# Convolved attention: PSUM banks dealt by use, POOL's powers and ACT's copies in other places

## The chip, the cores and the metric

One NeuronCore of a Trainium2 chip runs the whole program. The metric is the device time of one execution in microseconds; the median of several is given, and one execution is recorded by the hardware profiler.

## What is computed

A batch of 32 sequences of 256 tokens by 256 features passes through cross attention, two layers of local attention with a feed-forward part, a causal attention whose score maps are convolved, and a gated feed-forward part, each added to the residual after a layer norm. The change lies in the convolved attention (16 heads of 16 features, a 3x3 kernel for each sequence and head):

```python
q = (x @ Wq).reshape(B, T, H, hd).transpose(0, 2, 1, 3)
k = (x @ Wk).reshape(B, T, H, hd).transpose(0, 2, 1, 3)
v = (x @ Wv).reshape(B, T, H, hd).transpose(0, 2, 1, 3)
attn = jnp.einsum('bhqd,bhkd->bhqk', q, k) * scale
...
mask = causal_mask[None, None]
attn0 = jnp.where(mask, 0.0, attn).reshape(1, B * H, T, T)
attn = lax.conv_general_dilated(attn0, kernels, window_strides=(1, 1), padding=((K1 // 2, K1 // 2), (K2 // 2, K2 // 2)), feature_group_count=B * H, dimension_numbers=('NCHW', 'OIHW', 'NCHW')).reshape(B, H, T, T)
attn = jnp.where(mask, -jnp.inf, attn)
p = jax.nn.softmax(attn, axis=-1)
out = jnp.einsum('bhqk,bhkd->bhqd', p, v)
out = out.transpose(0, 2, 1, 3).reshape(B, T, D)
return out @ proj_W + proj_b
```

## The kernel before

The program is written engine by engine: each engine has its own block with its own loop over 16 steps of two sequences, and every hand-over between engines is a semaphore that the code names. Nothing reorders: an engine runs its instructions in the order of its code and stands at each wait. POOL is GpSimd, ACT is ScalarE, DVE is VectorE, PE is TensorE.

In a step the convolved attention handles 32 heads (two sequences of 16), numbered 0 to 31 here. Each engine loops over turns `u`; what follows is what it does in turn `u`.

- PE, from turn -4: in even turns the scores of heads u+4 and u+5 (`s3`, L709); the convolution of head u+1 as two banks of matmuls of shifted scores against banded kernels, first `c3m` (called m below, L724), then `c3o` (called o, L724, with the mask added by L728); the transposes of the probabilities of head u-1 (`t3`, L735); in even turns the outputs of heads u-4 and u-3 (L749). Five pieces for the first sequence stand between: its head outputs to tokens (`zk`, L697) at turn 20, features 7 (L453) at turn 22, two projected tiles (`p3`, L470) at turn 25, features 8 (L453) at turn 30.
- ACT: two copies of half of m of head u+1 (`third`, L943 and L944), the exponentials of head u (L834), and the copy of the transposed head u-2 to SBUF (`turned`, L842; "turned copy"). `features` (L823) copies half of the inserted features, `heads_out` (L935) the outputs of eight heads.
- DVE: adds third and m of head u+1 (L1413, ends `pq`), masks the scores of heads u+4 and u+5 into SBUF in even turns (L1402, ends `s0`), adds o and takes the minimum (L1423, ends `e3`). `tokens_out` (L1188) divides the head outputs, `add_conv` (L1386) adds the projected tiles to x and ends `x3`; then follow the moments of the next layer norm.
- POOL: three sums and differences of shifted scores of head u (L1546, L1547), and `scale`, the power that turns a variance into a reciprocal deviation (L1502; for the next step's input L1552).

PSUM has eight banks. `take(key, read, ring)` deals them: ring 0 turns through banks 0 to 5 (`RING = 6`), ring 1 through 6 and 7. Before PE writes a bank that it has dealt earlier in the step, it waits for the semaphore of that bank's last reader (`pe.wait_ge` in `take`, L435). All the uses above but the outputs (L749) share ring 0, in the order in which they are taken, so which reader a use waits for follows from that order.

Of the kernel before, what the change touches and what calls it, by code (L numbers as in the profile page):

```python
# [42 lines left out]
RING = 6  # L43
# [26 lines left out]
def bass_cross_local_conv_mix_kernel(nc, a, out):  # L70

    with ExitStack() as ctx:
# [294 lines left out]
        def _(pe):  # L367
# [58 lines left out]
            with pe.Fori(0, ITERS) as it:  # L426
                turn, readers = [0, 0], {}

                def take(key, read, ring=0):


                    b = turn[0] % RING if ring == 0 else RING + turn[1] % (8 - RING)
# [11 lines left out]
                def to_features(n, src, bb):  # L444

                    for m in range(KD):
                        b = take(("fT", n, m, bb), ((feat_a, feat_v)[m], feat_at(n, bb)))
# [13 lines left out]
                def to_tokens(key, reader, w, n=D, shift=False, src=None, col=0):  # L461

                    t = key[-1]
                    b = take(key, reader)
# [225 lines left out]
                def heads_to_tokens(bb):  # L690

                    for i2 in range(2):
                        b = take(("zk", bb, i2), (tok_ready, tok_at(7, 2 * bb + i2)))
# [6 lines left out]
                for u in range(-AHEAD, len(CONV) + 3):  # L700
                    if u % 2 == 0 and u + AHEAD < len(CONV):

                        pair = [(u + AHEAD + i, CONV[u + AHEAD + i][1], take(("s3", u + AHEAD + i), (s0_ready, u + AHEAD + i))) for i in range(2)]
# [10 lines left out]
                    if 0 <= u + 1 < len(CONV):  # L714
# [3 lines left out]
                        for part, read in enumerate((pq_ready, e3_ready)):  # L718
                            w = ("c3m", "c3o")[part]
                            b = take((w, u + 1), (read, u + 1))  # L720
# [9 lines left out]
                    if 1 <= u <= len(CONV):  # L730
                        b = take(("t3", u - 1), (pt3_ready, u - 1))
# [22 lines left out]
                    if u == H + 4:  # L754
                        heads_to_tokens(0)
                    if u == H + 6:
                        to_features(7, xn, 0)
                    if u == H + 9:
                        features_in(7, 0)
                        for t in range(2):  # L760
                            to_tokens(("p3", t), (x3_ready, 0), W["L1_xattn_proj_W"])
                    if u == H + 14:
                        to_features(8, xn, 0)
# [26 lines left out]
        def _(act):  # L790
# [19 lines left out]
            with act.Fori(0, ITERS) as it:  # L810
# [136 lines left out]
                for u in range(len(CONV) + 2):  # L947
                    if u + 1 < len(CONV):
# [3 lines left out]
                    if u >= 2:  # L952
                        turned(u - 2, ("t3", u - 2), P, pt3_ready)
                    if u % 8 == 3 and u > 8:
                        heads_out((u - 11) // 8)
                    if u == H + 7:
                        features(7, 0)
                    if u == H + 16:
# [35 lines left out]
        def _(dve):  # L994
# [138 lines left out]
            with dve.Fori(0, ITERS) as it:  # L1133
# [270 lines left out]
                for u in range(-AHEAD, len(CONV)):  # L1404
# [30 lines left out]
                    if u == H + 7:  # L1435
                        features(7, 0)
                    if u == H + 10:
# [4 lines left out]
                    if u == H + 5:  # L1442
                        tokens_out(0)
                features(8, 0)
# [33 lines left out]
        def _(pool):  # L1478
# [18 lines left out]
            with pool.Fori(0, ITERS) as it:  # L1497
# [40 lines left out]
                for u in range(len(CONV)):  # L1538
# [11 lines left out]
                    if u == H // 2 + 3:  # L1550
                        pool.wait_ge(x0_var, due(x0_var, it + 1, 0))
                        g.tensor_tensor(rstd[:], rstd[:], half[:, 0:NT], ALU.pow).then_inc(x0_rstd, 1)  # L1552
                    if u == H + 12:
                        scale(5, 0)
# [152 lines left out]
```

## Time and profile before

| | us |
|---|---|
| median of 3 runs | 7328.47 |
| lowest, highest | 7327.27, 7329.04 |
| profiled execution | 7323.5 |
| its span, first to last instruction | 7321.6 |
| PE, DVE, ACT, POOL busy in the span | 6422.9, 4154.9, 3187.2, 2243.8 |

In the timeline a row is a group of instructions of one line that follow each other: its start, its length, the engine, the line, what it writes and reads, how many. In brackets stand the idle time ahead of it and who ended it. PEld is the weight load of PE, beside the matmuls. PEclk is the granted share of TensorE's clock.

### The profile page before, as it was taken

The page shows a single profiled execution, that of the slowest core. Times are in us where ns is not written, and L with a number is a line of the kernel's source. Part 1 is how long each engine was busy: PE and PEld are TensorE (multiplying, and loading weights), DVE is VectorE, ACT ScalarE, POOL GpSimd, SP SyncE. Part 2 cuts the span into 40 slices and gives each one's busy share as a digit, 9 for nine tenths or more (in the row PEclk, how much of TensorE's full clock was granted, in tenths as well). Part 3 has the DMA queues.
Part 4 walks back from the last instruction along what each step waited for, and adds up shares of the span by engine and source line. Part 5 has one row for each costly group of instructions (what it writes and reads, how often), then busy time and mean ns, then how long its engine had stood idle before and what let it go on. Part 6 is the DMA issues. An engine that isn't in the chain of part 4 may idle for free.

```text
span 7321.6 us, 118379 instructions
## 1 busy us (share of the span) xinstructions
PE 6422.9 (88%) x38174; PEld 4994.1 (68%) x38430; DVE 4154.9 (57%) x11007; ACT 3187.2 (44%) x8480; POOL 2243.8 (31%) x2723
## 2 busy tenths in 40 slices
PE   6699898988989899898989989898898989989898
PEld 3477676766767677676766767677676766767677
DVE  4455556556555555556556555555656556555555
ACT  1244445344353444445354344444445354353444
POOL 0124233142323324233142423314232242423314
PEclk7799999999999999999999999999999999999999
DMA  3001010010100101010010101101010010101101
GB/s 109 7 7 43 7 37 19 7 49 1 48 7 24 31 7 43 7 39 17 8 47 1 49 7 26 30 7 46 4 39 17 9 46 1 49 7 26 30 7 45
DMA packets 313108, 184.20 MB, mean 25 GB/s; under 512 B 15252, under 2 KB 310164, under 8 KB 312468
## 3 DMA queue, kind: packets, MB, share of 16 engines
q1 hardware_dynamic: 312468, 176.08, 9.2%
q8 instruction: 351, 5.75, 0.3%
q14 instruction: 289, 2.37, 0.1%
HBM read 165.52 MB, written 10.52 MB: 24 GB/s over the span
## 4 chain that ended last, share of the span: by engine, by line
PE 40%; issue 39%; DVE 10%; POOL 7%; ACT 3%; POOLq 0%; DVEq 0%; ACTq 0%; DMA 0%; SPq 0%; another core or an unknown queue 0%
PE bank L724 11%; PE bank L470 4%; PE bank L481 4%; PE bank L709 3%; POOL e_cols L1511 2%; PE bank L735 2%; PE bank L673 2%; PE bank L749 2%; DVE h_cols L1282 2%; PE bank L645 2%; PE bank L592 2%; PE bank L624 1%; DVE ss L1269 1%; DVE o_cols L1291 1%; POOL o_cols L1546 1%
## 5 line engine op out<-in xcount | busy, mean ns | idle before, releaser
L724 PEld LDWEIGHTS bank<-qk_cols,o_cols 128*128 128x128 f32 x8192 | 1016.5, 202 | 250.4 <-issue 171.5
L724 PE MATMUL bank<-qk_cols,o_cols 128*128 128x129 f32 x8192 | 1108.8, 291 | 78.9 <-ACT e_cols L842 44.0
L834 ACT ACTIVATE e_cols<-e_cols,mx 128x256 f32<-128x256 f32 (+1 forms) x2048 | 859.3, 477 | 239.9 <-DVE mx L1196 227.8
L1502 POOL TENSOR_TENSOR rstd<-rstd,half 128x2 f32<-128x2 f32 x160 | 112.2, 701 | 2474.2 <-DVE rstd L1148 2474.2
L1546 POOL TENSOR_TENSOR o_cols<-h_cols 128x256 f32<-128x256 f32 x1024 | 614.5, 622 | 695.3 <-DVE h_cols L1402 618.6
L1413 DVE TENSOR_TENSOR e_cols<-bank,third 128x512 f32<-128x512 f32 x512 | 354.1, 692 | 808.2 <-ACT third L944 807.9
L1526 POOL TENSOR_TENSOR h_cols<-h_cols,rotl 128x256 f32<-128x256 f32 x512 | 545.4, 1085 | 801.0 <-DVE h_cols L1282 801.0
L470 PE MATMUL bank<-w_qkv,F 128*128 128x512 f32 x1536 | 685.2, 596 | 36.9 <-DVE h_cols L1282 25.8
L943 ACT COPY third<-bank 128x256 f32<-128x256 f32 x512 | 190.5, 372 | 1130.2 <-PE bank L724 1129.9
L481 PE MATMUL bank<-F,w_w 128*128 128x256 f32 x2816 | 621.0, 379 | 23.4 <-DVE F L1181 23.4
L842 ACT COPY e_cols<-bank 128x512 f32<-128x512 f32 (+1 forms) x1024 | 588.8, 577 | 112.7 <-PE bank L631 107.0
L481 PEld LDWEIGHTS bank<-F,w_w 128*128 128x128 f32 x2816 | 527.4, 189 | 102.3 <-ACT F L825 30.0
L1547 POOL TENSOR_TENSOR o_cols<-h_cols 128x512 f32<-128x512 f32 x512 | 574.7, 1122 | 0.0
L470 PEld LDWEIGHTS bank<-w_qkv,F 128*128 128x128 f32 x1536 | 283.3, 190 | 374.2 <-issue 290.8
L1196 DVE TENSOR_REDUCE mx<-e_cols 128x4 f32<-128x308 f32 (+2 forms) x640 | 384.8, 601 | 22.0
L836 ACT ACTIVATE e_cols<-e_cols,mx 128x77 f32<-128x77 f32 x1024 | 354.1, 348 | 93.4 <-DVE mx L1196 92.4
L1423 DVE CUSTOM_DVE_ANT_0 e_cols<-e_cols,bank 128x256 f32<-128x256 f32 x1024 | 388.3, 416 | 7.7 <-DVE e_cols L1413 7.7
L645 PE MATMUL bank<-V,e_cols 128*128 128x65 f32 x3072 | 392.0, 271 | 0.0
L1402 DVE TENSOR_TENSOR h_cols<-bank,keepT 128x512 f32<-128x512 f32 x512 | 329.9, 682 | 91.5 <-PE bank L709 48.8
L645 PEld LDWEIGHTS bank<-V,e_cols 128*128 128x128 f32 x3072 | 376.7, 193 | 2.4
L735 PE MATMUL bank<-w_ident,e_cols 128*128 128x128 f32 x2048 | 316.2, 278 | 51.1 <-DVE x L1386 38.9
L1345 DVE SCALAR_TENSOR_TENSOR h_cols<-bank,w_b,h_cols 128x512 f32<-128x512 f32 x192 | 144.0, 750 | 375.5 <-PE bank L481 321.6
(233 smaller groups left out, 11702.3 us busy)
## 6 DMA issues: line engine op xcount, KB each, us to landing
qk_cols<-tap_rows SPq DMA_DIRECT2D x512, 260.0 KB, 3.3
xin<-in_x SPq DMA_DIRECT2D x17, 512.0 KB, 3.5
out<-y SPq DMA_DIRECT2D x16, 512.0 KB
w_qkv<-in_L_ffn_wqkv SPq DMA_DIRECT2D x2, 1536.0 KB, 9.3
w_w<-in_w1p SPq DMA_DIRECT2D x2, 1408.0 KB, 13.3
ctxT<-in_ctxT SPq DMA_DIRECT2D x16, 154.0 KB, 3.2
tap_rows<-F SPq DMA_DIRECT2D x4, 514.0 KB, 7.2
w_w<-in_w2p SPq DMA_DIRECT2D x2, 768.0 KB, 12.7
```

The costliest lines, as they stand in the source:

```text
L470: last = mm(b[:, 0:n], lhs, w[:, k, col:col + n], start=k == 0, stop=k == KD - 1)
L481: last = mm(b[:, bb * T:(bb + 1) * T], w[:, k, m * P:(m + 1) * P], rhs(k, bb), start=k == 0, stop=k == KD - 1)
L645: last = mm(zs[h // 4][:, (h % 4) * (HD2 + 1):(h % 4 + 1) * (HD2 + 1)], PT[:, (u - 1) % PR, blk * P:(blk + 1) * P], V2[:, kt, h, :], start ...
L724: last = mm(b[:, lo:lo + P + 1], S4[:, (u + 1) % DR, n, jt, :], band[:, (u + 1) % BR, n, jt:jt + P + 1][:, ::-1], start=j == 0 and jt == 0 ...
L735: last = tp(b[:, (jt * 2 + i2) * P:(jt * 2 + i2 + 1) * P], E[:, (u - 1) % ER, i2 * T + jt * P:i2 * T + (jt + 1) * P], ident[:])
L834: last = f(e, e, ACT.Exp, bias=mx[:, u % ER, g:g + 1], scale=sign)
L842: copy(PT[0:rows, u % PR, :], bank_of(key)[0:rows, :]).then_inc(probs_turned, 1)
L1196: v.tensor_reduce(m, e, AX_X, ALU.max, negate=True).then_inc(ready, 1)
L1423: last = v.tensor_tensor_reduce(e[:, i, :], e[:, i, :], bank_of(("c3o", n))[:, i * T:(i + 1) * T], 1.0, HUGE, ALU.add, ALU.min, mx[:, n % ...
L1526: last = g.tensor_tensor(b4[:, :, lo:lo + HD2 // 2], q4[:, :, hi:hi + HD2 // 2], wide(rotl[:, l, t % 2, 2 * i + 1, lo:lo + HD2 // 2], [P, ...
L1546: g.tensor_tensor(S4[:, u % DR, n], after, middle, op)
L1547: last = g.tensor_tensor(S4[:, u % DR, 0:4:3].rearrange("p e j q -> p j q e"), s[:, :, 0:T].rearrange("p j (q e) -> p j q e", e=2), s[:, : ...
```

## The change

Rings have fixed banks now. Ring 0 (banks 0 to 5) and ring 1 (6, 7) stay for the rest of the step. In the convolved attention scores have banks 0 and 1, products m and o have banks 2 to 4, transposes have bank 5. The five inserted pieces of the first sequence take the products' banks. PE's matmuls stand in the order they had. ACT makes the turned copy first in its turn. Features (7,0) are copied by ACT and DVE one turn earlier, features (8,0) by ACT at turn 30 instead of 32 and by DVE at turn 30 instead of behind its loop; `tokens_out(0)` and the projection's add come one turn earlier on DVE. POOL's power for the next step's input moves three turns back, and the power of the norm behind this attention to the end of its loop.

```diff
-RING = 6
+RINGS = ((0, 1, 2, 3, 4, 5), (6, 7), (0, 1), (2, 3, 4), (5,))
...
-                turn, readers = [0, 0], {}
+                turn, readers = [0] * len(RINGS), {}
...
-                    b = turn[0] % RING if ring == 0 else RING + turn[1] % (8 - RING)
+                    b = RINGS[ring][turn[ring] % len(RINGS[ring])]
...
-                        pair = [(u + AHEAD + i, CONV[u + AHEAD + i][1], take(("s3", u + AHEAD + i), (s0_ready, u + AHEAD + i))) for i in range(2)]
+                        pair = [(u + AHEAD + i, CONV[u + AHEAD + i][1], take(("s3", u + AHEAD + i), (s0_ready, u + AHEAD + i), ring=2)) for i in range(2)]
...
-                            b = take((w, u + 1), (read, u + 1))
+                            b = take((w, u + 1), (read, u + 1), ring=3)
...
-                        b = take(("t3", u - 1), (pt3_ready, u - 1))
+                        b = take(("t3", u - 1), (pt3_ready, u - 1), ring=4)
...
-                        heads_to_tokens(0)
+                        heads_to_tokens(0, ring=3)
...
-                        to_features(7, xn, 0)
+                        to_features(7, xn, 0, ring=3)
...
-                            to_tokens(("p3", t), (x3_ready, 0), W["L1_xattn_proj_W"])
+                            to_tokens(("p3", t), (x3_ready, 0), W["L1_xattn_proj_W"], ring=3)
...
-                        to_features(8, xn, 0)
+                        to_features(8, xn, 0, ring=3)
```

On ACT:

```diff
                 for u in range(len(CONV) + 2):
+                    if u >= 2:
+                        turned(u - 2, ("t3", u - 2), P, pt3_ready)
                     if u + 1 < len(CONV):
                         second_product(u + 1)
                     if u < len(CONV):
                         exponentials(u, u, 2, T, e3_ready, p3_ready, sign=-1.0)
-                    if u >= 2:
-                        turned(u - 2, ("t3", u - 2), P, pt3_ready)
...
-                    if u == H + 7:
+                    if u == H + 6:
                         features(7, 0)
-                    if u == H + 16:
+                    if u == H + 14:
                         features(8, 0)
```

On DVE:

```diff
-                    if u == H + 7:
+                    if u == H + 6:
                         features(7, 0)
-                    if u == H + 10:
+                    if u == H + 9:
                         add_conv(0)
                         moments(5, 0, halves_of(x))
                     if u == H + 13:
                         normalised(5, 0, whole_of(x), xn)
-                    if u == H + 5:
+                    if u == H + 14:
+                        features(8, 0)
+                    if u == H + 4:
                         tokens_out(0)
-                features(8, 0)
```

On POOL:

```diff
-                    if u == H // 2 + 3:
+                    if u == H // 2 + 6:
                         pool.wait_ge(x0_var, due(x0_var, it + 1, 0))
                         g.tensor_tensor(rstd[:], rstd[:], half[:, 0:NT], ALU.pow).then_inc(x0_rstd, 1)
-                    if u == H + 12:
-                        scale(5, 0)
+                scale(5, 0)
                 scale(5, 1)
```

ACT in an even stretch of turns, before, from one head's third-copies (`third`) to the turned copy (from `bank` to the 128x512 part of `e_cols`):

```order
L939 REGISTER_ALU
L941 REGISTER_ALU
L943 COPY third<-bank 128x256
L944 ACTIVATE third<-bank 128x256
L834 ACTIVATE e_cols<-e_cols,mx 128x256 x2
L842 COPY e_cols<-bank 128x512
```

and now:

```order
L841 REGISTER_ALU
L842 COPY e_cols<-bank 128x512
L939 REGISTER_ALU
L941 REGISTER_ALU
L943 COPY third<-bank 128x256
L944 ACTIVATE third<-bank 128x256
L834 ACTIVATE e_cols<-e_cols,mx 128x256 x2
```

The turned copy stood behind the exponentials of its turn and now stands ahead of the third-copies, with a register instruction for its wait.

ACT at the end of the stage, before, from the exponentials of head 31 to the copy of the last outputs (`y`); `F<-bank` is features (8,0):

```order
L830 REGISTER_ALU
L834 ACTIVATE e_cols<-e_cols,mx 128x256 x2
L841 REGISTER_ALU
L842 COPY e_cols<-bank 128x512
L841 REGISTER_ALU
L842 COPY e_cols<-bank 128x512
L823 COPY F<-bank 128x256
L842 COPY e_cols<-bank 128x512
L935 COPY y<-bank 128x2x2x128
```

and now:

```order
L820 REGISTER_ALU
L823 COPY F<-bank 128x256
L841 REGISTER_ALU
L842 COPY e_cols<-bank 128x512
L830 REGISTER_ALU
L834 ACTIVATE e_cols<-e_cols,mx 128x256 x2
L841 REGISTER_ALU
L842 COPY e_cols<-bank 128x512
L841 REGISTER_ALU
L842 COPY e_cols<-bank 128x512
L935 COPY y<-bank 128x2x2x128
```

The features stood ahead of the last turned copy, behind those of heads 29 and 30; now they stand ahead of the copies of heads 29, 30 and 31 and of the exponentials of head 31.

POOL around the power of the norm behind this attention (L1502 before, L1503 now), before, behind the products of head 28 (the two register instructions at the end are those of head 29):

```order
L1546 TENSOR_TENSOR o_cols<-h_cols 128x256 x2
L1547 TENSOR_TENSOR o_cols<-h_cols 128x256x2
L1500 REGISTER_ALU
L1502 TENSOR_TENSOR rstd<-rstd,half 128x2
L1540 REGISTER_ALU
L1542 REGISTER_ALU
```

and now, with the products of head 31:

```order
L1541 REGISTER_ALU
L1543 REGISTER_ALU
L1547 TENSOR_TENSOR o_cols<-h_cols 128x256 x2
L1548 TENSOR_TENSOR o_cols<-h_cols 128x256x2
L1501 REGISTER_ALU
L1503 TENSOR_TENSOR rstd<-rstd,half 128x2
```

The power stood between the products of heads 28 and 29 and now follows those of head 31, ahead of the second sequence's power.

## Rows read from the trace of the kernel before

**Rows 1.** Engines of the page: busy us (share of the span), instructions.

```profile
PE 6422.9 (88%) x38174; PEld 4994.1 (68%) x38430; DVE 4154.9 (57%) x11007; ACT 3187.2 (44%) x8480; POOL 2243.8 (31%) x2723
```

**Rows 2.** Who waited for whom, TensorE: us in total, times, longest us.

```profile
PE bank L724 <- ACT e_cols L842: 44.0, 32, 2.1
...
PE bank L735 <- DVE x L1386: 38.9, 16, 2.4
...
PE bank L709 <- DVE xn L1188: 26.3, 16, 1.6
...
PE bank L709 <- ACT F L823: 13.1, 16, 0.8
...
PE bank L709 <- issue: 12.1, 27, 0.5
```

**Rows 3.** Windows: start:end, length, busy us (count) of PE, PEld, DVE, ACT, POOL; PEclk.

```profile
1898.00:1903.00 5.00, 3.70 (x18) 3.52 (x21) 1.53 (x4) 0.66 (x2) 5.00 (x8) 0.66 0.00 0
2772.00:2783.00 11.00, 9.67 (x42) 8.54 (x44) 3.11 (x9) 2.11 (x6) 7.44 (x10) 0.53 0.09 24
1929.81:1959.04 29.23, 29.02 (x230) 23.08 (x233) 18.49 (x67) 15.92 (x42) 18.67 (x26) 1.00 0.29 75
2000.00:2016.00 16.00, 11.45 (x66) 8.49 (x66) 6.29 (x26) 3.78 (x11) 5.29 (x8) 0.79 0.17 45
```

**Rows 4.** Timeline (start, length, engine, line, operation) of PE, even pair.

```profile
1959.24 1.13 PE L709 MATMUL bank<-h_cols,qk_cols 32*128 32x256 f32 x8
...
1962.41 0.60 PE L735 MATMUL bank<-w_ident,e_cols 128*128 128x128 f32 x4
...
1966.02 0.60 PE L735 MATMUL bank<-w_ident,e_cols 128*128 128x128 f32 x4
1966.55 1.13 PE L709 MATMUL bank<-h_cols,qk_cols 32*128 32x256 f32 x8
```

**Rows 5.** Timeline of ACT in the same turns: first third-copy, turned copy.

```profile
1965.18 0.37 ACT L943 COPY third<-bank 128x256 f32<-128x256 f32 x1 [1.68 <-PE bank L724]
...
1966.53 0.58 ACT L842 COPY e_cols<-bank 128x512 f32<-128x512 f32 x1
```

**Rows 6.** Timeline of PE: turn 23, projection of turn 25, turns 26 and 28.

```profile
1988.87 1.95 PE L724 MATMUL bank<-qk_cols,o_cols 128*128 128x129 f32 x16
...
1999.50 1.89 PE L470 MATMUL bank<-w_L_xattn_proj_W,F 128*128 128x256 f32 x8
2001.33 1.13 PE L709 MATMUL bank<-h_cols,qk_cols 32*128 32x256 f32 x8
...
2015.85 1.95 PE L724 MATMUL bank<-qk_cols,o_cols 128*128 128x129 f32 x16
```

**Rows 7.** Timeline of DVE: its memset, the end of e3(23), the add.

```profile
1966.76 0.06 DVE L1421 MEMSET fence<- 1x1 f32 x1
...
1988.87 0.42 DVE L1423 CUSTOM_DVE_ANT_0 e_cols<-e_cols,bank 128x256 f32<-128x256 f32 x1
...
2008.45 0.75 DVE L1386 TENSOR_TENSOR x<-x,bank 128x256 f32<-128x256 f32 x2
```

**Rows 8.** Timeline of POOL: the power ahead of the products of head 29.

```profile
2010.71 0.71 POOL L1502 TENSOR_TENSOR rstd<-rstd,half 128x2 f32<-128x2 f32 x1 [11.70 <-DVE rstd L1148]
```

**Rows 9.** Timeline of PE, last turns: features, transposes, outputs.

```profile
2025.41 0.66 PE L453 MATMUL bank<-w_ident,xn 128*128 128x128 f32 x4
2025.90 1.21 PE L735 MATMUL bank<-w_ident,e_cols 128*128 128x128 f32 x8
2027.04 2.11 PE L749 MATMUL bank<-e_cols,h_cols 128*17 128x256 f32 x16
```

**Rows 10.** Timeline of ACT, last turns: the features copy.

```profile
2027.19 0.38 ACT L823 COPY F<-bank 128x256 f32<-128x256 f32 x1
```

**Rows 11.** Timeline of DVE and PE at the start of the stage.

```profile
1896.11 1.89 DVE L1402 TENSOR_TENSOR h_cols<-bank,keepT 128x512 f32<-128x512 f32 x3 [3.05 <-PE bank L709]
...
1899.15 3.40 PE L724 MATMUL bank<-qk_cols,o_cols 128*128 128x129 f32 x16 [2.18 <-POOL o_cols L1547]
```

More of the change, by code:

```diff
@@ L442, in seq, with to_features @@
                     return F[:, m, bb, 1:T + 1]
-                def to_features(n, src, bb):
+                def to_features(n, src, bb, ring=0):
                     for m in range(KD):
-                        b = take(("fT", n, m, bb), ((feat_a, feat_v)[m], feat_at(n, bb)))
+                        b = take(("fT", n, m, bb), ((feat_a, feat_v)[m], feat_at(n, bb)), ring)
                         for t in (2 * bb, 2 * bb + 1):
@@ L459, in features_in, with to_tokens @@
                     pe.wait_ge(feat_v, due(feat_v, it, feat_at(n, bb)))
-                def to_tokens(key, reader, w, n=D, shift=False, src=None, col=0):
+                def to_tokens(key, reader, w, n=D, shift=False, src=None, col=0, ring=0):
                     t = key[-1]
-                    b = take(key, reader)
+                    b = take(key, reader, ring)
                     for k in range(KD):
@@ L689, in _, with heads_to_tokens @@
                 pe.wait_ge(ones3_ready, due(ones3_ready, it, 0))
-                def heads_to_tokens(bb):
+                def heads_to_tokens(bb, ring=0):
                     for i2 in range(2):
-                        b = take(("zk", bb, i2), (tok_ready, tok_at(7, 2 * bb + i2)))
+                        b = take(("zk", bb, i2), (tok_ready, tok_at(7, 2 * bb + i2)), ring)
                         for q in range(4):
```

## The prediction, made before the change was run

> **What bounds the kernel now.** I read the page's table of engines first: TensorE is busy 88% of the span and no other engine over 57% [rows 1], so time is won where TensorE stands still or runs at its lower clock. Then the list of who waited for whom, TensorE's part, for the lines of the convolved attention [rows 2]: L724 (products) waits 44.0 us for ACT's turned copies, L735 (transposes) 38.9 us for DVE's add of the projection, L709 (scores) 26.3 us for DVE's head outputs and 13.1 us for ACT's features. There are sixteen steps, so that is 2.75, 2.43, 1.64 and 0.82 us in each. Every one is a wait for a bank, since scores use neither head outputs nor features. A fifth row, L709 behind "issue", is used at the end.
>
> Then the timeline of one step, the one whose scores start at 1894.98. In its even turns TensorE has no gap: two heads take 1966.55 - 1959.24 = 7.31 us [rows 4], and over four pairs it is busy 29.02 of 29.23 us at full clock [rows 3]. Nothing that frees a bank earlier can shorten these turns. The loss sits in three places. (1) L724's 2.75 us a step is one wait of 2.12 us at turn 26, the longest that rows 2 name, and 0.63 us at turn 3. (2) At turns 22 and 24 L709 waits the 1.64 and 0.82 us. (3) From 2001.33 to 2015.85, turns 26 and 27, TensorE does what it does elsewhere in 7.31 us, and takes 14.52 [rows 6]. Of the 7.21 us lost, 2.12 and 2.43 are waits of rows 2, and 2.66 is clock: 0.79 of full in that stretch [rows 3], which is the lower level (1.2 against 2.4 GHz) for some 6.7 of 16 us, after the waits.
>
> Why turn 26 stops: the bank that o27 (second product of head 27) takes was last used by a transposed head. ACT copies that only behind the third-copies of head 27, which wait for m27. So o27 is late, DVE's e3(27) too, and its add of the projection, which stands behind e3(27). The transposes of head 25 wait for that add, as they were dealt a bank that the projection had used. POOL stands 11.70 us in the same stretch at its power [rows 8]. Its products for head 29 are needed only at turn 28, so this hides behind the other stall and would show when that one goes.
>
> **The change, part by part.**
>
> *Even turns, new banks: nothing.* TensorE is the bound there, so I look for new waits alone. Scores of heads u+4 and u+5 need banks that DVE read two turns earlier; m of head n needs e3(n-2), o needs the add for n-1: all of an earlier turn. The transposes have one bank and need ACT's copy of the head before. That copy now comes first in ACT's turn, in the 1.68 us in which ACT waited for m [rows 5]. Transposes that start at 1962.41 [rows 4] are through at 1963.0; the copy takes 0.58 us [rows 5], so it ends by 1963.7, and the next transposes come at 1966.02 [rows 4]. Slack 2.3 us.
>
> *Turn 3:* m4 no longer follows a transposed head in its bank: 0.63 us saved.
>
> *Turns 20 to 25:* scores have banks of their own, so 1.64 and 0.82 us go. The five inserted pieces now take product banks, and products wait for the pieces' readers. I followed the ring of three: DVE now reads the head outputs in turn 20, where it stood idle, just before o22 wants the bank; ACT and DVE copy features (7,0) in turn 22, before o24 and m25 want theirs. One wait is new: two banks of features put m24 on the bank of o23, so it needs e3(23). That ends at 1988.87 + 0.42 = 1989.29 [rows 7], and m24 starts at 1988.87 [rows 6]; both move up together, so m24 waits 0.42 us.
>
> *Turns 26, 27:* o27 takes the bank of the first projected tile. The projection ends at 1999.50 + 1.89 = 2001.4 [rows 6], DVE's two adds of 0.38 us each [rows 7] at about 2001.9, and o27 is due at 2001.33 + 1.1 for scores and 1.0 for m27, 2003.4: 1.5 us of slack, and no turned copy in that ring. So the 7.21 us go, waits and clock. POOL's power for this norm moves behind its last products. Head 31 there needs o28, of turn 27; three operations and the power (0.71 us [rows 8]) later it is done, in turn 28, and DVE asks in turn 29. Left in its place it would stop POOL, then TensorE. The other power, three turns later, ends a POOL wait that delayed nobody: nothing.
>
> *Ramp:* two banks for scores, where four heads filled four. Heads 2 and 3 wait for DVE's masking of heads 0 and 1, which starts at 1896.11 and takes 1.89/3 = 0.63 us each [rows 11]. They start at about 1897.4, take 1.1 us, and end 0.6 us before the first product, which waits for POOL until 1899.15. Hidden; if not, up to 1 us.
>
> *Last turns, dearer.* ACT's features (8,0) move ahead of the last three turned copies, and wait there for two of four transposes that start at 2025.41 [rows 9], to about 2025.8. That copy (0.38 us, [rows 10]) ends at 2026.3, the turned copy of head 29 behind it (0.58) at 2026.85. The transposes of head 30, with one bank, need it and start at 2026.95, where now they start at 2025.90 [rows 9]. Those of head 31 then need the copy of head 30: 0.6 + 0.1 + 0.58 + 0.1 = 1.4 us later, 2028.35. The output products start at 2028.85, not at 2027.04 [rows 9]: 1.8 us dearer. Ends: 0.6 us if the features are no obstacle, 2.5 if a stretch at the lower clock comes on top. TensorE stands idle twice here for about 0.8 us.
>
> *Counters:* banks are used other numbers of times per step, so fewer waits share a register. ACT has 30 register instructions more in the program, DVE 12, TensorE as many as before, POOL 7 and SP 6 fewer. The trace prices none; the nearest row, DVE's one-element memset, is 0.06 us [rows 7]: at most 42 x 0.06 = 2.5 us a step, at least nothing. Twenty-three of ACT's stand at turned copies, most in its idle time: I take 0.3 us.
>
> *Sum of a step:* 0.63 + 1.64 + 0.82 + 7.21 = 10.30 saved; 0.42 + 1.8 + 0.3 = 2.52 lost; 7.78 net. Times 16: 124 us. The profiled execution took 7323.5 us, 1.9 over its span of 7321.6 and 5 below the median 7328.5 of the timed runs. I take the 124 off the median: **7204 us**.
>
> **Rivals.**
>
> *Clock, dearer.* The clock falls in this stage after idle stretches. At the ramp, behind the 2.18 us wait [rows 11], it is at the lower level for 3.4 us in the step shown (0.66 over 5 us) and for 10.3 us in another (0.53 over 11 us) [rows 3]. If the two new gaps of the last turns bring one stretch of 3.4 us, 1.7 us of work is lost, 27 in all: 7231. If every ramp becomes a long one too, 5 of 16 steps lose 3.4 us more: 7248. The Trainium skill ("TensorE: Matmul & The Clock Gate", section "A second HAM failure mode: psum-queue depth-cycling") speaks against this change here: cycling through PSUM banks can leave small idle times between groups of matmuls, and the clock then goes up and down. By that rule the narrower rings should cost clock in the even turns too; rows 3, with clock 1.00 and 0.21 us idle over four pairs, do not show it for the ring of six.
>
> *Clock, cheaper.* The long ramp is in 11 of 16 steps: L709's 27 waits behind "issue" [rows 2] are the 16 at the stage's start and 11 at turn 0, which stand only where the ramp is long. Spread over two shorter gaps, the ramp's idle might leave all of them short: 11 x 3.4 = 37 us, 7167.
>
> *The stall stays in part.* If DVE's add of turn 25 slips by over 1.5 us, o27 waits for it as the transposes do now, 2.4 us, and the clock falls again, 2.66: 5 of the 7.21 us stay, 7285.
>
> *Slower: the one bank of transposes.* If ACT got to the turned copy only behind its exponentials, as now, TensorE would wait in every turn: the copy ends at 1966.53 + 0.58 = 1967.1 [rows 5], the transposes are due at 1966.02, 1.1 us in each of 512 turns, 563 us: 7767. It decides once the copy slips by its 2.3 us, and the balance turns at 7.78/32 = 0.24 us a turn beyond that. Against it: ACT is idle just where the copy now stands [rows 5].
>
> **How the numbers follow.** Forecast 0.65 (7180 to 7230, from the bounds of the last turns and the counters); clock dearer 0.17 (7231 to 7250); clock cheaper 0.10 (7165 to 7180); stall in part 0.05 (7285); slower 0.03 (7767). The range 7165 to 7250 leaves out the last two and some of each clock case. Faster by over 0.2% (15 us, about what a measurement of this kernel can tell from no change): all but the slow case and a sliver, 0.96; within 0.2% 0.01; slower 0.03.
>
> **What would show it.** Right: L724 no longer waits for ACT's turned copies, L735 no longer for DVE's add, L709 no longer for head outputs or features; clock 1.00 from turn 5 to turn 30; the even pair still 7.31 us; L735 waits for turned copies some 0.8 us twice at the end of each step, and L724 0.4 us for DVE at turn 23. Wrong: a pair longer than 7.31 us, L735 waiting for a turned copy in every turn, or L724 waiting for DVE's add at turn 26.

## The result, and the profile of the changed kernel

The changed kernel takes **7195.44 us** (median of four runs, 7194.21 to 7199.42), the kernel before, in the same runs, 7327.87 us. The ratio is 0.9824, with a 95% interval from 0.9807 to 0.9841: 132 us less, where the prediction had 124 and 7204 us. The profiled execution took 7194.21 us and its span is 7192.4 us, 129.2 below the span of before. The page's table of engines, in the columns of [rows 1]:

```profile
PE 6414.6 (89%) x38430; PEld 4968.4 (69%) x38430; DVE 4166.1 (58%) x11007; ACT 3233.3 (45%) x8480; POOL 2247.7 (31%) x2723
```

The engines do what they did, in a shorter span. Where the 129 us went is in the list of who waited for whom, TensorE's part. These are all rows of the scores (L709), products (L724) and transposes (L735):

```profile
PE bank L735 <- ACT e_cols L842: 22.5, 32, 0.7
PE bank L709 <- DVE h_cols L1402: 21.5, 16, 1.3
...
PE bank L709 <- ACT h_cols L929: 10.6, 16, 0.7
PE bank L724 <- DVE mx L1423: 6.5, 16, 0.4
...
PE bank L724 <- issue: 4.4, 9, 0.5
```

Read against [rows 2]: the four waits that the prediction removes are gone (44.0, 38.9, 26.3 and 13.1 us). Others stand in their place. The transposes wait for ACT's turned copy, twice a step. The products wait 0.4 us for DVE once a step. The first scores of a stage wait 0.7 us for ACT's copy of the values (L929), where 0.5 us stood behind "issue" before. And the scores of heads 2 and 3 wait for DVE's masking (L1402) once a step; this one covers what was a wait of the first product for POOL [rows 11], which has left the list. Before, it stood there as

```profile
PE bank L724 <- POOL o_cols L1547: 34.9, 16, 2.2
```

In windows of the changed kernel (columns as in [rows 3]) there are, one under the other: four even pairs; turns 26 and 27, from the scores' start to the products of head 29; the start of a stage; its last turns.

```profile
1920.45:1949.68 29.23, 29.23 (x234) 23.08 (x234) 18.32 (x57) 16.66 (x43) 18.43 (x26) 1.00 0.29 74
1975.39:1982.61 7.22, 7.22 (x60) 5.85 (x60) 4.82 (x17) 3.31 (x9) 2.66 (x5) 1.00 0.31 79
1872.00:1883.00 11.00, 10.51 (x49) 8.78 (x48) 3.94 (x10) 2.11 (x6) 7.17 (x10) 0.54 0.10 26
1992.00:1998.00 6.00, 4.25 (x35) 2.14 (x31) 0.58 (x3) 3.47 (x8) 0.00 (x0) 1.00 0.00 0
```

Turns 26 and 27 take 7.22 us, all of it busy and at full clock, where [rows 6] had 14.52 us and [rows 3] a clock of 0.79. The even pairs are as they were. The start of the stage still runs at about half clock, and the last turns now have 1.75 us without a matmul in 6.00.

For the sum I took the starts of the products' matmuls out of each trace, and averaged each stretch over the sixteen steps (us; "m5" is the start of head 5's products; the start is that of the first scores; the last outputs count by the start of their last matmul; the last two rows are over the fifteen steps that have a next one):

```
stretch                 before   changed   difference
start to m0               4.18      4.27      +0.09
m0 to m5                 19.15     18.77      -0.38
m5 to m20                54.76     54.76       0
m20 to m26               26.05     23.99      -2.06
m26 to m29               18.91     11.58      -7.33
m29 to m31                6.05      6.05       0
m31 to the last outputs   6.87      8.23      +1.36
to the next step's start 302.79   303.15      +0.36
step                    438.68    430.73      -7.95
```

Sixteen times 7.95 is 127 us, the difference of the two spans but for 2 us.

### The profile page after: what moved, and what is told of

It reads as the page before. It is cut to its first block, busy times and chain, and to the rows that moved or that the text cites. A ratio compares the mean times of both kernels' runs of the same rounds, so it can differ in the third digit from the quotient of the medians.

```text
span 7192.4 us, 119042 instructions
## 1 busy us (share of the span) xinstructions
PE 6414.6 (89%) x38430; PEld 4968.4 (69%) x38430; DVE 4166.1 (58%) x11007; ACT 3233.3 (45%) x8480; POOL 2247.7 (31%) x2723
## 4 chain that ended last, share of the span: by engine, by line
PE 45%; issue 35%; DVE 11%; POOL 6%; ACT 3%; POOLq 0%; DVEq 0%; SPq 0%; ACTq 0%; DMA 0%
PE bank L724 13%; PE bank L470 5%; PE bank L481 5%; PE bank L709 4%; POOL e_cols L1512 2%; PE bank L735 2%; PE bank L673 2%; PE bank L749 2%; DVE h_cols L1282 2%; PE bank L645 2%; PE bank L592 2%; PE bank L624 2%; DVE ss L1269 1%; DVE o_cols L1291 1%; PE bank L728 1%
## 5 line engine op out<-in xcount | busy, mean ns | idle before, releaser
L724 PEld LDWEIGHTS bank<-qk_cols,o_cols 128*128 128x128 f32 x8192 | 996.0, 198 | 179.0 <-issue 178.4
L724 PE MATMUL bank<-qk_cols,o_cols 128*128 128x129 f32 x8192 | 1086.3, 287 | 10.9 <-DVE mx L1423 6.5
L1503 POOL TENSOR_TENSOR rstd<-rstd,half 128x2 f32<-128x2 f32 x160 | 112.0, 700 | 2311.7 <-DVE rstd L1148 2311.7
L470 PE MATMUL bank<-w_qkv,F 128*128 128x512 f32 x1536 | 686.5, 596 | 37.3 <-DVE h_cols L1282 26.3
L1423 DVE CUSTOM_DVE_ANT_0 e_cols<-e_cols,bank 128x256 f32<-128x256 f32 x1024 | 388.2, 416 | 11.3 <-DVE e_cols L1413 11.3
L1402 DVE TENSOR_TENSOR h_cols<-bank,keepT 128x512 f32<-128x512 f32 x512 | 327.7, 682 | 77.0 <-PE bank L709 77.0
L823 ACT COPY F<-bank 128x256 f32<-128x256 f32 x224 | 82.4, 368 | 610.3 <-PE bank L453 604.5
```

The source lines that it names most:

```text
L470: last = mm(b[:, 0:n], lhs, w[:, k, col:col + n], start=k == 0, stop=k == KD - 1)
L724: last = mm(b[:, lo:lo + P + 1], S4[:, (u + 1) % DR, n, jt, :], band[:, (u + 1) % BR, n, jt:jt + P + 1][:, ::-1], start=j == 0 and jt == 0 ...
L1423: last = v.tensor_tensor_reduce(e[:, i, :], e[:, i, :], bank_of(("c3o", n))[:, i * T:(i + 1) * T], 1.0, HUGE, ALU.add, ALU.min, mx[:, n % ...
```

## The experiments

The runs below were made on two chips. On one the kernel before takes 7304 and 7310 us in two series of runs, on the other 7317 us, so kernels are compared by their ratio to the kernel before, run between them. The changed kernel was not run there again; the version with POOL's power alone put back, at 0.9831, is what stands nearest to it. Microseconds worked out from ratios are for 7328 us; those of a step come from the stretches of the table above, taken from the one trace of each kernel. Every edit is against the changed kernel, where nothing else is said.

**ACT's turned copy behind the exponentials again** (banks as changed).

```
                 for u in range(len(CONV) + 2):
-                    if u >= 2:
-                        turned(u - 2, ("t3", u - 2), P, pt3_ready)
                     if u + 1 < len(CONV):
                         second_product(u + 1)
                     if u < len(CONV):
                         exponentials(...)
+                    if u >= 2:
+                        turned(u - 2, ("t3", u - 2), P, pt3_ready)
```

> The changed kernel with one part undone: ACT's turned copy stands behind the exponentials of its turn again, the rings stay. Theory (the copy's place is what makes one bank for the transposes possible): the copy then ends some 3.2 us after m starts, the transposes are due at 2.1 us, so TensorE waits 1.1 to 1.2 us in every one of 32 turns, 16 steps: 7195 + 560 to 615 = 7755 to 7810 us, more if the clock falls. Rival (the order on ACT does not matter, there is slack enough either way): 7195 us.

Measured: 7777.98 us, ratio 1.0649 (1.0628 to 1.0671). TensorE's longest row:

```profile
PE bank L735 <- ACT e_cols L842: 488.8, 496, 1.5
```

The transposes wait for ACT in 496 of 512 turns, 0.99 us each. Against the changed kernel it is 0.0825 x 7328 = 605 us, 1.18 us a turn, where the prediction's slower rival had 1.1. The waits are 489 of the 605 us; the clock from m5 to m30 is 1.00, as in the changed kernel. Of the two places of the copy, one bank for the transposes goes without these waits only with the copy first.

**The bank rule undone**: all uses deal from the shared ring of six, and the three edits of order stay.

```
                 def take(key, read, ring=0):
+                    ring = min(ring, 1) if ring < 2 else 0
```

> The changed kernel with one part undone: all uses of the convolved attention share the ring of six banks again; ACT's order, the earlier pieces on DVE and ACT and POOL's powers stay as changed. Theory A (the other parts alone empty the banks in time, and the rings only add waits): the waits of the scores and of turn 26 stay away, the new ones (0.4 us at turn 23, 1.4 us in the last turns) go: 7195 - 16 x 1.8 = 7167 us. Theory B (the rings are what took the waits away): turns 22 to 27 lose their 2.1 and 7.3 us again, 7195 + 16 x 9.4 - 29 = 7317 us.

Measured: 7148.97 us, ratio 0.9786 (0.977 to 0.9803), below the changed kernel's 0.9824. TensorE's rows of the stage (this kernel's lines lie one lower):

```profile
PE bank L725 <- POOL o_cols L1549: 34.9, 16, 2.2
...
PE bank L736 <- ACT e_cols L835: 19.0, 16, 1.2
...
PE bank L710 <- issue: 8.1, 16, 0.5
```

All four waits of [rows 2] are gone without the new banks. The stage is 2.33 us a step shorter than in the changed kernel: 0.85 from m20 to m26, 0.47 in the last turns, and about 1.0 at the start, where the clock differs from step to step (see the ramp below). Most of the 0.85 us is at turn 23, whose products start 0.49 us after the inserted features here and 1.06 as changed, behind a wait for their bank. The banks fixed by use, the change's main part, cost 28 us here by the ratios.

**One part alone in the kernel before**: POOL's power last, and ACT's turned copy first.

```
 before.py, first run                         before.py, second run
-   if u == H + 12:                           +   if u >= 2:
-       scale(5, 0)                           +       turned(u - 2, ...)
+scale(5, 0)        # behind the loop             if u + 1 < len(CONV):
                                                      second_product(u + 1)
                                                  ...
                                              -   if u >= 2:
                                              -       turned(u - 2, ...)
```

> The kernel before with one part of the change alone: POOL's power of the norm behind this attention stands at the end of its loop. Theory (POOL's 11.7 us stand hides behind the stall of turn 26): no change, 7328 us. Rival (POOL's power is what stops turns 26 and 27): up to 7.2 us a step less, 7328 - 115 = 7213 us.

Measured: 7308.17 us, ratio 1.0008 (0.9998 to 1.0018). POOL's power was hidden, as the prediction said of the kernel before.

> The kernel before with one part of the change alone: ACT's turned copy first in its turn. Theory (the stall of turn 26 has two links, the bank behind ACT and the bank behind DVE's add; the second stays): 0.63 us at turn 3 go, the 2.1 us wait of o27 goes, but the transposes of head 25 then wait about 3.1 us for the add, so some 1.5 us are left of it, and the clock still falls: 2.2 us a step, 7328 - 35 = 7293 us. Rival (the first link is all of it): 0.63 + 7.2 us, 7328 - 125 = 7203 us.

Measured: 7266.29 us, ratio 0.9948 (0.9932 to 0.9965), 38 us less. TensorE's rows of the stage:

```profile
PE bank L735 <- DVE x L1386: 52.1, 16, 3.3
PE bank L724 <- POOL o_cols L1547: 34.9, 16, 2.2
PE bank L709 <- DVE xn L1188: 26.3, 16, 1.6
...
PE bank L709 <- issue: 8.1, 16, 0.5
PE bank L709 <- ACT F L823: 5.3, 16, 0.3
```

The 44.0 us behind the turned copies are gone, but the transposes now wait 3.3 us for the add, not 2.4 [rows 2]: 13 of the 44 come back there, since TensorE arrives earlier and the add does not.

**The add back at turn 26**, in the version with the shared ring.

```
+                    ring = ring % 2 if ring < 2 else 0; b = RINGS[...]   # shared ring
...
-                    if u == H + 9:
+                    if u == H + 10:
                         add_conv(0)
```

> The shared ring of six back for every use, and DVE's add of the projection back from turn 25 to turn 26 (u == H + 10); the rest as changed. Theory A (the wait of transposes for the add, which was the largest single wait of the kernel before, is taken away by the add's earlier turn alone and not by the separate bank rings): a wait of 2.4 to 3.3 us of the transposes' turn on DVE's add comes back, TensorE's clock falls behind it, and the time is 4 to 6 us a step above that of the shared ring with the early add: ratio 0.987 to 0.993. Theory B (ACT's earlier turned copy or POOL's later power had taken it away): ratio 0.977 to 0.981 as with the early add.

Measured: 7251.74 us, ratio 0.9917 (0.9901 to 0.9934), 0.0131 above the shared ring with the early add: 96 us. The timeline of TensorE at turns 26 and 27, its window from scores to m29, and DVE's add:

```profile
1982.02 1.13 PE L709 MATMUL bank<-h_cols,qk_cols 32*128 32x256 f32 x8
...
1988.60 1.09 PE L735 MATMUL bank<-w_ident,e_cols 128*128 128x128 f32 x4 [3.47 <-DVE x L1386]
1989.62 1.90 PE L749 MATMUL bank<-e_cols,h_cols 128*17 128x256 f32 x8
```

```profile
1982.02:1994.28 12.26, 8.79 (x58) 6.45 (x59) 5.05 (x18) 3.31 (x9) 2.65 (x5) 0.86 0.17 45
```

```profile
1987.12 0.41 DVE L1423 CUSTOM_DVE_ANT_0 e_cols<-e_cols,bank 128x256 f32<-128x256 f32 x1
...
1987.80 0.75 DVE L1386 TENSOR_TENSOR x<-x,bank 128x256 f32<-128x256 f32 x2
```

The add stands behind e3(27) (L1423), and the transposes, dealt one of the projection's banks, wait 3.47 us for it. Behind that wait eight output products take 1.90 us in place of the 1.04 of an even turn: the clock has fallen. 12.26 - 7.22 = 5.04 us, of which 3.47 is the wait and the rest clock. So with the turned copy first the early add removes the stall, in the old ring too, and it is the largest part of the gain: from m26 to m29 5.05 us a step, 81 us; the rest of the 96 lies at the ramp, 1.04 us a step. The early add without the turned copy first was not run. The same with separate banks was not tried: there o27 takes the first projected tile's bank, and so needs an add that would stand behind e3(27), which needs o27; neither could go on.

**POOL's power back in its loop.**

```
+                    if u == H + 12:
+                        scale(5, 0)
-                scale(5, 0)
```

> The changed kernel with one part undone: POOL's power of the first sequence's moments goes back into its loop, at turn 28 (u == H + 12). Theory A (my reckoning from the changed kernel's order): the add and its moments now come at turn 25, so the power finds its input long there, POOL stops for nothing, and the time is that of the changed kernel, ratio to the kernel before 0.981 to 0.984. Theory B (what my prediction said: left in its place it would stop POOL and then TensorE): TensorE gets back a part of the wait at turns 27 to 29, at most the 7.3 us a step that went there, 7.3 x 16 = 117 us, ratio 0.984 to 0.998, and a wait on e3 or pq of 1 us or more shows in TensorE's waits at turn 28 or 29.

Measured: 7190.31 us, ratio 0.9831 (0.9815 to 0.9848), the changed kernel's. POOL's timeline there:

```profile
1971.27 0.71 POOL L1503 TENSOR_TENSOR rstd<-rstd,half 128x2 f32<-128x2 f32 x1 [4.35 <-DVE rstd L1148]
1971.94 1.19 POOL L1547 TENSOR_TENSOR o_cols<-h_cols 128x256 f32<-128x256 f32 x2
```

POOL does stop, for 4.35 us where [rows 8] had 11.70, but its products behind it still come in time, and TensorE's list has no new wait for them. (One row is new, L709 behind "issue" with 5.7 us, at turn 0 of each step; the runs with late features, where the power stands as changed, have it too.) The moved power is worth nothing with the old order or with the new one.

**The last turns, in two steps**: ACT's features (8, 0) late again; then also two banks for the last three heads' transposes.

```
-                    if u == H + 14:
+                    if u == H + 16:
                         features(8, 0)
```

> The changed kernel with ACT's features (8, 0) alone back from turn 30 to turn 32 (u == H + 16), behind the last turned copies. Measured in the changed kernel: the stretch from turn 31's convolution to the last products of the heads is 8.23 us a step, 1.36 us longer than before, with two waits of 0.73 and 0.68 us of the transposes for ACT. Theory A (both parts that my prediction named cost there: the features copy ahead of the turned copies, about 0.6 us, and the one bank of the transposes, about 0.75): the stretch falls to about 7.6 us, 0.4 to 0.9 us a step, 6 to 14 us, ratio to the kernel before 0.980 to 0.9825. Theory B (the features copy costs all of it): 1.3 us a step, stretch 6.9, ratio 0.979 to 0.981. Theory C (the bank costs all of it): no change, 0.9815 to 0.985.

Measured: 7172.19 us, ratio 0.981 (0.9794 to 0.9826).

```
-  b = take(("t3", u - 1), (pt3_ready, u - 1), ring=4)
+  b = take(("t3", u - 1), (pt3_ready, u - 1), ring=4 if u - 1 < 29 else 2)
```

> The changed kernel with features (8, 0) late as in the run before, and the transposes of the last three heads (29 to 31) dealt to the two banks of the scores, which are free there, instead of their one bank. Theory A (both parts cost): the stretch from turn 31's convolution to the last products falls to 6.7 to 7.0 us, against about 7.6 with the features alone: 1.2 to 1.5 us a step below the changed kernel, 19 to 24 us, ratio 0.978 to 0.981. Theory B (the features copy costs all of it): the same time as the run before, to 0.2 us a step.

Measured: 7167.31 us, ratio 0.9804 (0.9788 to 0.9821). The ratios' intervals overlap, so the stretch decides: from m31 to the last outputs 8.23 us as changed, 7.27 with the late features, 6.71 with both. The row of waits at the transposes as changed (22.5 us, 32 times) becomes, with the late features:

```profile
PE bank L735 <- ACT e_cols L842: 10.8, 16, 0.7
```

and has left the list with both. So 0.96 us belongs to the features and 0.56 to the bank. Of the features I had expected less, 0.6.

**The ramp**: scores of heads 2 and 3 in the products' banks.

```
-  take(("s3", ...), (s0_ready, ...), ring=2)
+  take(("s3", ...), (s0_ready, ...), ring=3 if u == 2 - AHEAD else 2)
```

> The changed kernel, with the scores of heads 2 and 3 of each stage, which in it wait 1.35 us for DVE's masking of the scores of heads 0 and 1, dealt to the three banks of the products, which are empty there. Measured from the first convolution of a stage to the fifth: before 15.48 us, changed kernel 15.17, shared ring of six with all else as changed 14.24. Theory A (the two banks of the scores hold up the start of the stage, and this was not hidden as my prediction had it): the stretch falls to 14.1 to 14.5 us, 0.7 to 1.1 us a step, 11 to 18 us, and TensorE's waits on L1402 at L709 go (ratio 0.979 to 0.982). Theory B (the wait is covered by the wait for POOL that stands in its place, and the differences of the stretch are the clock's): the wait goes over to the first convolution and POOL, 0 to 0.3 us a step, ratio 0.981 to 0.985.

Measured: 7203.09 us, ratio 0.9842 (0.982 to 0.9864), no better than as changed. TensorE's timeline at the start of a stage, first as changed, then with this edit:

```profile
1871.01 1.26 PE L709 MATMUL bank<-h_cols,qk_cols 32*128 32x256 f32 x8 [1.35 <-DVE h_cols L1402]
1872.76 3.78 PE L724 MATMUL bank<-qk_cols,o_cols 128*128 128x129 f32 x16 [0.49 <-issue]
```

```profile
1873.90 2.00 PE L709 MATMUL bank<-h_cols,qk_cols 32*128 32x256 f32 x16 [0.66 <-ACT h_cols L929]
1878.08 3.81 PE L724 MATMUL bank<-qk_cols,o_cols 128*128 128x129 f32 x16 [2.18 <-POOL o_cols L1548]
```

The wait for DVE goes, and the one for POOL is back in full: the first product starts 4.23 us after the first scores as changed, 4.18 here. So the two banks of the scores do not hold up the first product. Further on the edit is not clean: two uses more shift the products' ring, its products wait for DVE's e3 twice a step and not once (10.5 us, 32 times), and m20 to m26 takes 0.28 us more.

Behind the first product the versions differ by the clock, but so do the steps of one trace. These are windows from m0 to m4 in three steps of the version with the shared ring and the late add (columns as in [rows 3]):

```profile
3190.71:3203.57 12.86, 12.66 (x90) 11.40 (x93) 7.94 (x22) 5.42 (x15) 11.22 (x15) 0.89 0.23 62
580.29:594.40 14.11, 13.70 (x91) 12.21 (x94) 7.88 (x22) 5.42 (x15) 11.30 (x15) 0.80 0.21 57
1013.09:1029.14 16.05, 15.64 (x90) 13.84 (x93) 8.23 (x22) 5.44 (x15) 11.86 (x15) 0.70 0.19 50
```

The work is the same, and what differs is how long the lower level of the clock lasts. The averages of m0 to m4 (15.17 us as changed, 15.62 here, 14.24 and 15.28 with the shared ring and the early or the late add) are mixtures of such short, middle and long stretches. In the six traces with the shared ring, the kernel before among them, 30 of 96 steps have the short one; in the six with banks by use none of 96 has. That the banks by use cost clock at the ramp is suggested by this count; what in them would do it, no run separates.

**Both findings joined**: shared ring, early add, turned copy first, features (8, 0) late.

```
+                    ring = ring % 2 if ring < 2 else 0; b = RINGS[...]
...
-                    if u == H + 14:
+                    if u == H + 16:
                         features(8, 0)
```

> The shared ring of six back for every use, as in the experiment that beat the changed kernel (ratio 0.979), and ACT's features (8, 0) back to u == H + 16, behind the last turned copies; ACT's turned copy first, DVE's add at turn 25 and POOL's power last are kept. Theory A (the 1.2 us that TensorE waits for ACT at the transposes of head 31 come from the features copy that stands ahead of the last exponentials): that wait goes, the stretch from turn 31 to the last products falls from 7.76 to about 6.9 us, and the time by 0.9 to 1.2 us a step, 14 to 19 us, ratio 0.976 to 0.977. Theory B (the features copy is then waited for by the next product, at the end of the loop): what the turns give back comes in behind them, ratio 0.978 to 0.980 as without this edit.

Measured: 7133.95 us, ratio 0.9758 (0.9741 to 0.9774). The last stretch is 6.71 us, as expected by theory A (about 6.9). L735 has no row left; the stage has two:

```profile
PE bank L724 <- POOL o_cols L1548: 35.0, 16, 2.2
...
PE bank L709 <- issue: 12.8, 29, 0.5
```

**Work put into the one wait that is left**: two of the four value products go between the first four scores and the first product. The edit is shown against the version before it.

```
-                for t in range(NT):
+                for t in range(2):
                     to_tokens(("v3", t), (v3_ready, t), W["L1_xattn_Wv"])
-                pe.wait_ge(qk3_ready, ...)
-                pe.wait_ge(v3_ready, ...)
-                pe.wait_ge(ones3_ready, ...)
+                pe.wait_ge(qk3_ready, ...); readers = {...}   # without banks whose reader is qk3_ready
...
+                    if u == 2 - AHEAD:
+                        for t in range(2, NT):
+                            to_tokens(("v3", t), (v3_ready, t), W["L1_xattn_Wv"])
+                    if u == 4:
+                        pe.wait_ge(v3_ready, ...)
+                        pe.wait_ge(ones3_ready, ...)
```

> A try for a faster kernel: the version of the second experiment of this call (shared ring of six, features (8, 0) late), and TensorE's last two of the four value products of the stage put between the first four scores and the first convolution, where TensorE otherwise waits 2.2 us for POOL. Theory A (the wait at the stage's start and the half-speed clock behind it belong together): the two products of about 0.5 us each cover about 1 us of the wait, and the clock stays up for longer: between 1 and 6 us a step, 16 to 96 us, ratio 0.963 to 0.974. Theory B (the clock falls anyway, and the two products only move): 0.3 to 1 us a step, ratio 0.973 to 0.976. It would be slower than without the move if ACT's copies of those two products, which then come behind, hold up its first second product: up to 1.2 us a step, ratio 0.979.

Measured: **7051.92 us**, ratio 0.9642 (0.9626 to 0.9658), the fastest of all, 85 us below the version before it by the ratios and 133 below the changed kernel. Timeline and window at the start of a stage (its scores are L707, its products L728):

```profile
1840.09 2.00 PE L707 MATMUL bank<-h_cols,qk_cols 32*128 32x256 f32 x16 [0.23 <-DVE qk_cols L1380]
1842.02 1.99 PE L470 MATMUL bank<-w_L_xattn_Wv,F 128*128 128x256 f32 x8
1844.31 2.05 PE L728 MATMUL bank<-qk_cols,o_cols 128*128 128x129 f32 x16 [0.30 <-POOL o_cols L1552]
1846.51 1.13 PE L707 MATMUL bank<-h_cols,qk_cols 32*128 32x256 f32 x8
1847.57 2.05 PE L728 MATMUL bank<-qk_cols,o_cols 128*128 128x129 f32 x16
```

```profile
1840.00:1851.00 11.00, 10.47 (x77) 8.84 (x79) 5.74 (x17) 3.28 (x10) 8.71 (x13) 1.00 0.09 26
```

The two products (1.99 us) stand where TensorE waited 2.2, and the first product comes as early after the first scores as it did (4.22 us on average, 4.18 without the move). The clock stays at 1.00 behind it: m0 to m4 takes 11.50 us in each of the sixteen steps, where the version before it takes 12.8 to 16.1 and 14.07 on average. The same 11 us in that version, in one of its three steps with the short low stretch:

```profile
1858.29:1869.29 11.00, 8.58 (x58) 7.62 (x60) 4.27 (x11) 1.52 (x5) 8.67 (x12) 0.84 0.10 26
```

Of the 5.23 us that a step gains, about 2.57 is this clock. About 2.83 lies in the rest of the step (the two are averages over sixteen and fifteen stretches, so their sum is a little off), from which the two products were taken (3.62 us for four in the version before it), so about 1.8 of it is their own time. The remaining 1.0 is less than the 1.7 us by which the rest of the step differs between nine other traces (302.2 to 303.9 us). The edit also shortens the idle time ahead of the first scores, from 0.51 to 0.23 us; the run does not tell what this does to the clock from what the filled wait does.

## Why the prediction was right, point by point

- **Turns 26 and 27** (7.21 us predicted): 7.33. The cause was as read, both waits and the clock behind them. The run with the late add shows that, with the turned copy first, it hung on the add. The step's wording, that the new banks let these turns go, is too much: with the shared ring and the new order they go as well.
- **Turns 20 to 25** (2.46 saved, 0.42 lost, so 2.04): 2.06. That these agree is luck: two errors cancel. With the shared ring and the new order m20 to m26 takes 23.14 us, 2.91 less than before and not 2.46, and the banks by use take back 0.85 of it and not 0.42. The new wait is at turn 23 as predicted:

```profile
1962.69 0.66 PE L453 MATMUL bank<-w_ident,xn 128*128 128x128 f32 x4
1963.75 2.02 PE L724 MATMUL bank<-qk_cols,o_cols 128*128 128x129 f32 x16 [0.41 <-DVE mx L1423]
```

- **Even turns** (nothing): 54.76 us from m5 to m20 in both, and a clock of 1.00 from m5 to m30 in all sixteen steps. The prediction set against this a rule of the Trainium skill ("TensorE: Matmul & The Clock Gate", section "A second HAM failure mode: psum-queue depth-cycling"), by which the narrower rings should cost clock here. The window above has 29.23 of 29.23 us busy and a clock of 1.00, so the trace does not show it.
- **Last turns** (1.8 lost, 0.6 to 2.5): 1.36. Mechanism and order are as worked out, the two waits shorter than the 0.8 us predicted:

```profile
1992.16 0.66 PE L453 MATMUL bank<-w_ident,xn 128*128 128x128 f32 x4
1993.55 0.66 PE L735 MATMUL bank<-w_ident,e_cols 128*128 128x128 f32 x4 [0.73 <-ACT e_cols L842]
1994.89 0.66 PE L735 MATMUL bank<-w_ident,e_cols 128*128 128x128 f32 x4 [0.68 <-ACT e_cols L842]
1995.47 1.79 PE L749 MATMUL bank<-e_cols,h_cols 128*17 128x256 f32 x16
```

  From the features to the outputs it is 3.31 us, 1.68 more than the 1.63 of [rows 9]; the outputs themselves then take 1.79 in place of 2.11.
- **Ramp** (0.63 saved at turn 3, the scores' wait hidden): 0.29 saved from the start to m5. Hidden it was, as the run with the products' banks shows. The wait at turn 3 is gone too, and it gave more than its 0.63: among steps with the middle stretch of the lower level m0 to m4 is 13.95 us where it was 14.88, among those with the long one 15.90 where it was 16.85. The mix took most of this back. Before, 5 steps of 16 have the short stretch, 3 the middle one and 8 the long one; now none, 6 and 10. The sum held this mix fixed, and the prediction counted the middle stretches as long ones (11 of 16).
- **Clock rivals**: the cheaper one did not come. Of the dearer one the second half came in part: no short ramp is left, and from the first scores to m5 the lower level lasts 9.0 us a step on average where it was 7.5. At half clock that is 0.75 us of work a step, 12 us in all, and it lies in the ramp's 0.29. The first half did not come: the clock in the last turns is 1.00 in all sixteen steps; what a low stretch right behind them could have cost lies in the next term.
- **Counters** (0.3 lost, 0 to 2.5): the rest of the step is 0.36 longer, but in nine of the eleven traces of the experiments (all but the first and the last told of here) it lies between 302.2 and 303.9 us, two of them of the kernel before with one part changed (302.2 and 302.6), so neither a cost of the counters nor one of the clock is resolved in it.
- **POOL's power**: the sentence that, left in its place, it would stop POOL and then TensorE was wrong in its second half. I had not moved its input along: with the add a turn earlier POOL waits 4.35 us, and that is covered. It carried no term of the sum.
- **The slower rival** did not come, and with the copy behind its price was about right (1.1 us a turn predicted as a wait; 1.18 measured, of which the wait is 0.99).

The terms add up to 7.78 us a step predicted and 7.95 measured. They lie so near partly by luck: the last turns were 0.44 us cheaper than predicted and the ramp gave 0.34 less. What the prediction did not ask is which part of the change earns them. By the runs, for 7328 us: the turned copy first, in the old order, 38 us; the add a turn earlier, behind it, 96 by the ratios and 81 by its stretch; POOL's power nothing; the banks fixed by use cost 28 by the ratios, which are uncertain by some 17, and 21 by the stretches without the ramp (0.85 + 0.47 = 1.32 us a step); features (8, 0) two turns early cost another 15 to 17 by the stretches (0.96 us a step as changed, 1.05 with the shared ring). DVE's head outputs and features (7, 0) a turn earlier were not run alone: m20 to m26 takes 26.19 us with the turned copy first alone and 23.14 with the shared ring and all the new order, 3.05 us a step or 49 us. That is likely theirs, since the two waits of the scores are gone there, but it was not separated.

## What to carry to other kernels

When a ring of buffers makes one use wait for another, ask first which reader is late and whether it can be put earlier in its own engine's order: here that removed the same waits as separate banks, without the waits that smaller rings bring. A change of several parts is predicted as a sum, but each part that moves an order deserves the question whether the others are still needed. A wait that no reordering of its releaser shortens is a place for independent work; at a clock that falls behind waits, such work can earn more than the wait: here 2.0 us of it in a wait of 2.2 earned 5.2 us a step, about half of it clock.

## What the hardware showed that I had not expected

- With two products of 1.99 us in a wait of 2.2 us TensorE's clock stayed at 1.00 over the 11 us from the first scores on, and up to m4 in all sixteen steps. Without them the same 11 us have 0.84 in a step with the short low stretch, and 0.54, which is mostly the lower of the two levels (1.2 of 2.4 GHz), in a step of the changed kernel with the long one. Idle times of 0.23 and 0.30 us that were left did not bring it down.
- How long the lower level lasts behind the same 2.2 us wait differs from step to step within one execution: m0 to m4 takes 12.86, 14.11 or 16.05 us for the same matmuls. So one step, or one trace, is not enough to compare two versions there. What decides between the three stays open.
